# Gathers of expert results: at most four in flight

**Profile.** The page is one execution under the profiler, slowest core; times in us unless marked ns, Lnnn a source line. Parts: engine busy times, 40 slices in busy tenths (PEclk is TensorE's granted clock), DMA queues, the critical chain, the costliest instruction groups (busy, mean ns, idle before and its releaser), DMA issues.

```text
span 1437.2 us, 29214 instructions
## 1 busy us (share of the span) xinstructions
PE 1321.9 (92%) x8754; PEld 1175.5 (82%) x8754; DVE 953.2 (66%) x2008; ACT 723.3 (50%) x1664; POOL 608.8 (42%) x587
## 2 busy tenths in 40 slices
PE   5999999999999899999999999999889888889884
PEld 4888898888888787887788888888778887888883
DVE  5667666666667777687966666666687543466538
ACT  2555555555555455555455555555345544455441
POOL 4647455474431312303154453630005554554556
PEclk9999999999999999999999999999999999999997
DMA  3364665646623000000021111111359998999953
GB/s 122 114 202 137 213 204 185 202 145 206 221 97 106 15 16 16 27 5 26 5 67 40 64 51 44 44 62 60 132 191 354 377 357 275 336 387 390 324 164 100
DMA packets 120184, 218.55 MB, mean 152 GB/s; under 512 B 9504, under 2 KB 91424, under 8 KB 120096
## 3 DMA queue, kind: packets, MB, share of 16 engines
q1 hardware_dynamic: 56688, 132.58, 26.7%
q10 hardware_dynamic: 51120, 51.26, 10.6%
q0 software_dynamic: 12288, 33.57, 6.7%
HBM read 121.42 MB, written 95.94 MB: 151 GB/s over the span
## 4 chain that ended last, share of the span: by engine, by line
PE 76%; DVE 10%; issue 4%; DMA 4%; ACT 3%; another core or an unknown queue 2%; SPq 1%; ACTq 0%; DVEq 0%; POOL 0%
PE ps_s L760 8%; PE ps_t L819 8%; PE ps_s L762 7%; PE ps_s L761 7%; PE ps_x L760 6%; PE ps_x L761 6%; PE ps_x L762 6%; PE ps_z L760 5%; PE ps_z L762 5%; PE ps_z L761 5%; DMA ring<-ws 4%; PE ps_t L760 3%; PE ps_t L762 3%; PE ps_t L761 3%; PE ps_s L953 2%
## 5 line engine op out<-in xcount | busy, mean ns | idle before, releaser
L1079 ACT ACTIVATE prob<-ps_s,neg_max 128x128 f32<-128x128 f32 (+7 forms) x256 | 189.4, 741 | 257.7 <-DVE neg_max L1267 253.6
L1282 DVE TENSOR_TENSOR pT_lo<-ps_t,pT_hi 128x512 fp32r<-128x512 f32 (+2 forms) x320 | 189.7, 604 | 104.8 <-ACT pT_hi L1095 93.2
L1095 ACT ACTIVATE pT_hi<-ps_t 128x512 fp32r<-128x512 f32 (+2 forms) x320 | 161.4, 533 | 95.1 <-PE ps_t L819 92.7
L1267 DVE TENSOR_REDUCE neg_max<-ps_s 128x1 f32<-128x128 f32 (+7 forms) x256 | 187.1, 750 | 15.3 <-PE ps_s L762 8.3
L658 POOL DMA_INDIRECT xs<-xn,slots x128 | 125.9, 984 | 146.6 <-PE ps_z L762 101.9
L819 PE MATMUL ps_t<-ident,prob 128*128 128x128 f32 x1152 | 170.8, 274 | 10.1 <-ACT prob L1079 4.9
L819 PEld LDWEIGHTS ps_t<-ident,prob 128*128 128x128 f32 x1152 | 136.8, 140 | 33.7 <-DVE pT_lo L1282 5.7
L760 PE MATMUL ps_s<-k_hi,q_hi 128*128 128x512 f32 (+2 forms) x384 | 154.7, 403 | 0.0
L760 PE MATMUL ps_s<-ring,a_hi 128*128 x384 | 116.2, 303 | 26.1 <-SPq L503 10.2
L573 POOL TENSOR_TENSOR a_hi<-raw_a,zero 128x512 fp32r<-128x512 f32 x32 | 33.3, 1041 | 246.7 <-PE ps_x L762 156.6
L1479 DVE TENSOR_TENSOR h<-sg,ps_s 128x256 f32<-128x256 f32 x112 | 47.0, 419 | 135.8 <-ACT sg L1129 103.8
(11 more groups left out here) (282 smaller groups left out, 3856.4 us busy)
## 6 DMA issues: line engine op xcount, KB each, us to landing
ring<-ws SPq DMA_DIRECT2D x60, 768.0 KB
ws<-split_to SPq DMA_DIRECT2D x34, 768.0 KB, 4.1
xs<-taken SPq DMA_DIRECT2D x16, 1536.0 KB, 9.7
xq<-xs ACTq DMA_DIRECT2D x48, 512.0 KB
xs<-yq ACTq DMA_DIRECT2D x48, 512.0 KB
raw<-experts_dram SPq DMA_DIRECT2D x34, 384.0 KB, 4.6
raw_a<-w_a_dram SPq DMA_DIRECT2D x15, 512.0 KB, 4.9
raw_o<-w_o_dram SPq DMA_DIRECT2D x31, 128.0 KB
```

Of the source, the lines that this page charges most:

```text
L1079: act.activation(prob[c][:, j, 0:width(r)], ps_s[r % 2][:, 0:width(r)], ACT.Exp, bias=neg_max[:, r:r + 1], accum_out=row_sum[:, c, j:j + 1 ...
L1095: act.activation(to, ps_t[m % 2][:, j * P:], ACT.Copy).then_inc(s_hi, 1)
L1267: dve.tensor_reduce(neg_max[:, r:r + 1], ps_s[r % 2][:, 0:width(r)], AX.X, ALU.max, negate=True).then_inc(s_max, 1)
L1282: dve.tensor_tensor(lo, ps_t[m % 2][:, j * P:], hi.bitcast(F32), ALU.subtract).then_inc(s_bank_free, 1)
```

**Timings so far.**

- time, median of 3 runs (lowest, highest): 1435.04 us (1434.35, 1441.54)
- the profiled execution's own time, its span: 1438.96 us, 1437.2 us
- busy: PE, DVE, ACT, POOL: 92%, 66%, 50%, 42%
- DMA share, 1250 to 1300 us: 1.04, 387 GB/s
- DMA share, 1300 to 1325 us: 1.05, 397 GB/s
- DMA share, 1375 to 1400 us: 0.53, 161 GB/s
- DMA share, 1400 to 1420 us: 0.37, 110 GB/s
- DVE busy, 1400 to 1420 us: 19.03 of 20 us
- PE waiting for SPq L503 and L496, from 1190 us on: 10.2 and 4.8 us

**Computes.**

```python
x = x + attn(layernorm(x), W_K, W_Q, W_V, W_O)      # 16 heads of 128
t = layernorm(x).reshape(-1, 256)
idx, w = route(t)                                   # 8 of 32 experts, weights sum to 2.5
coeff = zeros((T, 32)).at[arange(T)[:, None], idx].add(w)
for g, u, d, c in experts:
    out += c[:, None] * ((silu(t @ g.T) * (t @ u.T)) @ d.T)
shared = silu(t @ shared_gate.T) * (t @ shared_up.T) @ shared_down.T
x = x + out + shared
```

**Change tried.** The Python constant `OPEN` is 4. From the fifth gather on, GpSimd waits, right before it issues gather `i`, on the semaphore that gather `i - 4` raises when it has landed. Order, buffers and the other waits stay.

```diff
--- before.py
+++ after.py
@@ -101,7 +101,7 @@
 TASKS = [("s", 0, NT), ("m", 0, PT), ("m", 1, PT), ("s", 1, NT)]
 TAIL = 36
 COMBINE = NT + PT + 6
-YQ, XQ, GATHERS = 4, 4, 62
+YQ, XQ, GATHERS, OPEN = 4, 4, 62, 4
 SCATTER_FROM, GATHER_FROM = 15, 15 + NT * TOPK // 2
 
 
@@ -730,6 +730,10 @@
                 yg[n], None, xs[b],
                 bass.IndirectOffsetOnAxis(ap=slots[b][:, t, k:k + 1], axis=0)).then_inc(s_yg[n], 16)
 
+        def landed(i):
+
+            pool.wait_ge(s_yg[i % GATHERS], 16 * (i // GATHERS) + 16)
+
         pool.wait_ge(s_slots, 2)
         for i in range(NT * TOPK):
             behind_task(SCATTER_FROM + i // 2)
@@ -748,6 +752,8 @@
                     if i >= GATHERS:
                         pool.wait_ge(s_acc, i - GATHERS + 1)
                     behind_task(GATHER_FROM + i // 2)
+                    if i >= OPEN:
+                        landed(i - OPEN)
                     gather(b, k * NT + t)
 
     @block.tensor
```

**Estimate beforehand.** VectorE's combines were taken to bound the last stretch, TensorE to pace tasks and gathers before it. With 0 us added on the final chain and some 0.05 us per gather off it, the forecast was 1435.5 us, range 1430 to 1444.

**After the run.** About level: a run takes 0.23% more time than it did.

| | before | with the change |
|---|---|---|
| time, median of 33 runs (lowest, highest) | 1435.13 us (1431.66, 1441.54) | 1438.75 us (1434.01, 1445.15) |
| the profiled execution's own time | 1438.96 us | 1435.45 us |

The ratio is 1.0023, 95% interval 1.0013 to 1.0033: some 3 us more, within half a per cent. The profiled execution with the change is one of its quickest runs and stands on the other side of that difference, so the two traces can't be subtracted to find 3 us. They do show what the wait did.

What follows compares the result with a forecast made beforehand.

Steps and rivals of the forecast that it cites:

- The fourth last gather is on average 7.2 us old, landings take 2.8 to 5.5 us, so the wait is mostly satisfied.: GpSimd's gathers: at one start per 1.80 us, with median landing 4.1 us, the new wait is mostly satisfied already.
- the sum: Whole kernel: 0 us added on the final chain, some 0.05 us of sequencer time per gather off it.
- a loss of 0.5 us in a burst: Gathers in a burst at 1.25 us pitch: four make 5.0 us, so 0.5 us may be lost, absorbed by the lead.
- The lead of 53.6 us absorbs it.: First gather starts at 1198.2 us, first combine at 1251.8; this 53.6 us lead absorbs gather delays.
- The end stays, since the last gather is 8.3 us behind the fourth last.: Kernel end: last gather starts at 1427.16, fourth last began at 1418.84 and has landed; last combine group stays at 1431.89.
- the final chain: Last stretch, where VectorE's combines run back to back and the chain of waits ends on them; 0 us added.
- 0.05 us of sequencer time per gather, off the path.: GpSimd: the added semaphore wait costs some 0.05 us per gather, by estimate, off the final chain.
- The way to the slower side: 1250 to 1325 us: 12 us landings lose 77 us against 54 lead, end near 1458; slower by over 0.5%: chance 0.18.

**Why the prediction was right.**

The prediction was about 1435.5 us, a change within half a per cent; measured were 1438.75 us against 1435.13, ratio 1.0023 (1.0013 to 1.0033). The main cause of the small outcome: in the kernel before the fourth last gather had already landed when a gather was issued in 114 of 124 cases, and the tasks ask for gathers, on average, no faster than four in flight can deliver them. Landings take 5.6 us in the loaded stretch (gathers started from 1240 to 1340 us; the DMA share is 1.04 from 1250 to 1300 us), and a released gather starts 1.1 us after the landing that releases it, so four in flight give one gather per (5.6 + 1.1) / 4 = 1.7 us; the kernel before issues its first 64 at one per 114.0 / 64 = 1.8 us. The wait shifts the 65th gather by 4.4 us, while the first gather leads its combine by more than 50 us, and the shift is gone by the 97th. How near this is to the edge: with three in flight the kernel took 1453.85 us (ratio 1.0117), with two 1512.18 us (1.0514). With two, VectorE waited 114.9 us for landings. With three it waited only 1.4 us for them, and the time went in stretches where TensorE nearly stood still while GpSimd caught up.

- "The fourth last gather is on average 7.2 us old, landings take 2.8 to 5.5 us, so the wait is mostly satisfied." Right in its conclusion, thin in its grounds. The landings that the profile listed for the kernel before were few; from the DMA packets they are 5.6 us in the middle and 6.7 at most where the DMA engines are full, and gathers come in groups, not evenly. In the trace before, 10 of 124 gathers start before the fourth last has landed, by 2.0 us in all.
- The delay from a landing to the gather that it releases was left out of the sum. It is 1.1 us. With it, 37 of those 124 would have come too early, by 28.5 us in all if nothing else moved; in the trace with the change 13 gathers are released by a landing, after 23.0 us of idle time. This is the term that was mis-sized: a loss of 0.5 us in a burst was forecast, and the longest idle gap that a landing ended is 3.4 us, of which 0.3 us is the usual gap. The sum still came to nothing, since this idle time took the place of other waits: GpSimd sat idle before gathers for 110.2 us in the kernel before and for 108.1 us with the change.
- "The lead of 53.6 us absorbs it." Right up to the last gather. No combine waits for a gather in the trace with the change; in that of its repetition one does, the last, for 1.4 us.
- "The end stays, since the last gather is 8.3 us behind the fourth last." Right: 8.3 us again, and the added wait doesn't hold it. But the last gather stands nearer to the final chain than this says: in the kernel before it landed only 0.9 us before its combine began, since its instruction took 3.53 us. With the change it took 1.15 us and landed 3.4 us before its combine.
- "0.05 us of sequencer time per gather, off the path." An estimate without rows behind it, right as far as can be measured: the gap between gathers back to back is still 0.30 us, and with the waits in place but on gathers 32 back, where all but one were satisfied at once, the kernel took 1437.50 us beside 1437.57.
- The way to the slower side was landings of 12 us in the loaded stretch, which would use up the lead. They are 6.9 us at the longest (7.2 in the repetition), so it didn't come at four. That late gathers can use up the lead is shown: with two in flight VectorE waited 114.9 us for landings.

The prediction did not foresee the 3 us, and they stay open. The change measured again on another occasion gave a ratio of 1.0005 (0.9988 to 1.0021); as many waits, of which all but one held nothing, 0.9999 (0.9980 to 1.0019); four waits per gather, none of which held it, 1.0019 (1.0002 to 1.0036). The last reads 0.2% with nothing held, so 3 us can't be laid on the holding; nor do these intervals exclude it. One candidate shows in the traces and was not tested: the end has hardly any slack. Beside VectorE's last combines some of the last gathers' instructions take 2.0 to 3.9 us in place of 0.95, and where such ones fall late, the last combines wait: 1.4 us in the repetition of the change, 3.0 us with the four waits per gather that held nothing, none in the kernel before and in the profiled execution with the change. One execution of each can't tell whether this goes with the change.

The landing itself can be put beside a page: the Trainium skill, "DMA: Bandwidth & Descriptors", section "Anatomy of one DMA — SWDGE (gpsimd) path", fits the time of one DMA issued from GpSimd as about 2.0 us plus its bytes divided by 436e3, in us, which by estimate is 2.3 us for the 128 KB of a gather. The shortest landings here, 2.3 to 2.4 us, agree; the 5.6 us in the loaded stretch are more than twice that, and there the measurement decides.

**What to carry to other kernels.**

In this kernel a limit on the gathers in flight cost little as long as (landing + 1.1 us) divided by the limit stayed below the average pitch at which they are asked for, with the landing taken from the stretch where the DMA engines are full, and from all gathers, not only from those that somebody waited for. For another kernel both times have to be read anew. The edge was near: within half a per cent at four, 1.2% at three, 5.1% at two. Reckon with what follows a lag as well: with three in flight the lead absorbed it, and the kernel still lost time while the lag was made good in long bursts.

**What the runs showed of the hardware.**

Long bursts of gathers from GpSimd went with a near standstill of the other engines. With three in flight, 14 gathers at 1.25 us each in 17 us left TensorE 13 matmuls (126 in that stretch with four in flight); with two in flight for the first 64 gathers and no limit behind, a burst of 32 left it 16 in 30 us (180 in the kernel before). In the latter run ScalarE began no activation from 1395.0 to 1423.7 us; the burst lasted from 1378.5 to 1419.1. A small form of it may be in the kernel before: it issued six gathers back to back from 1361.1 to 1368.3 us, and ScalarE began no activation from 1363.2 to 1369.8. But that is weak: in the same trace a burst of six from 1329.7 us on has no gap of ScalarE over 3 us, nor has one from 1359.8 us on with the change, and a gap of 7.0 us (1229.8 to 1236.8) comes where no gather was started. No run isolates this: that the gathers cause the standstill is inferred from the times alone, and what resource is short is open. The DMA engines were not (share 0.35 and 0.36 in those stretches). Late instructions are not a likely cause either: with three in flight the two instruction queues started no packet between 1368.9 and 1407.1 us, and TensorE took up its work again at 1404.4, before the next one came. From 1384 to 1402 us that trace has no DMA packet but those of the gathers.

Gathers beside VectorE's combines were slower to issue as well: from 1400 us on, where VectorE is busy for 19.03 of 20 us in the kernel before, three gather instructions take 2.3 to 3.5 us, against a median of 0.95 over the whole span; this too is seen together, and no run isolates it.
